# Edge list of 192 places in three chunks with forward sums, node rows and mix in two halves, and part of the far histogram as signs on ScalarE

**Trace summary.** One profiled execution on the slowest core, in us unless ns is written; L12 is line 12 of the kernel. 1 busy time (PEld: TensorE's weight loads), 2 busy tenths in 40 slices (PEclk: granted clock), 3 DMA queues, 4 the chain that ended last, 5 costly groups with the idle time before them and its releaser, 6 DMA issues. The chain is left out here.

```text
span 1153.4 us, 10813 instructions
## 1 busy us (share of the span) xinstructions
PE 474.2 (41%) x3583; PEld 376.6 (33%) x3583; DVE 680.3 (59%) x2435; ACT 131.0 (11%) x247; POOL 202.8 (18%) x213
## 2 busy tenths in 40 slices
PE   6973536337218896779853501010058300000000
PEld 6663536236215444567753301010047300000000
DVE  5999999578767765577692300000001599991087
ACT  2310000033022322200110200000013000000011
POOL 0000000000000000100000777767700000003621
PEclk9996687759656997776755655555556555555555
DMA  6000000100000000000001111101100000002001
GB/s 142 1 1 1 1 1 1 39 2 4 2 1 1 1 1 1 20 1 1 1 1 24 20 10 10 10 9 9 10 1 1 1 0 0 0 0 113 9 0 36
DMA packets 30498, 14.11 MB, mean 12 GB/s; under 512 B 25289, under 2 KB 30025, under 8 KB 30033
## 3 DMA queue, kind: packets, MB, share of 16 engines
q1 hardware_dynamic: 21376, 9.89, 3.3%
q0 software_dynamic: 6144, 2.37, 2.4%
q10 hardware_dynamic: 2904, 0.98, 0.6%
HBM read 8.51 MB, written 4.72 MB: 11 GB/s over the span
## 5 line engine op out<-in xcount | busy, mean ns | idle before, releaser
L1848 POOL DMA_INDIRECT gathered<-node_table,list_src_i x160 | 151.8, 949 | 53.9 <-issue 53.9
L1894 DVE TENSOR_TENSOR expert_out<-bank,e_b 128x512 f32<-128x512 f32 x16 | 11.1, 692 | 246.8 <-issue 106.3
L434 PE MATMUL bank<-dst_one_hot 128*128 128x128 bf16 x1024 | 74.0, 247 | 67.2 <-DVE dst_one_hot L497 67.2
L434 PEld LDWEIGHTS bank<-dst_one_hot 128*128 128x128 bf16 x1024 | 72.7, 114 | 68.9 <-DVE dst_one_hot L497 68.9
L1882 PE MATMUL bank<-e_w,segment_rows 128*128 128x64 f32 x256 | 47.2, 367 | 95.6 <-issue 53.1
L1882 PEld LDWEIGHTS bank<-e_w,segment_rows 128*128 128x128 f32 x256 | 46.1, 281 | 100.5 <-issue 56.3
L497 DVE TENSOR_SCALAR dst_one_hot<-dst_hi 128x256 bf16<-128x256 bf16 x512 | 75.5, 403 | 1.1 <-ACT edge_keys_then_tokens L379 1.0
L1869 PE MATMUL bank<-h_features,e_w 64*128 64x512 f32 x64 | 28.7, 937 | 113.3 <-ACT segment_rows L1908 92.1
L497 DVE TENSOR_SCALAR dst_one_hot<-dst_lo 128x256 bf16<-128x256 bf16 x512 | 74.7, 413 | 0.0
L1854 POOL DMA_INDIRECT node_rows<-segment_table,segment_end_i x32 | 30.2, 943 | 226.2 <-DMA segment_table<-segment_rows 216.7
L1869 PEld LDWEIGHTS bank<-h_features,e_w 64*128 64x128 f32 x64 | 13.6, 287 | 124.2 <-ACT segment_rows L1908 95.4
(11 more groups left out here) (407 smaller groups left out, 1100.0 us busy)
## 6 DMA issues: line engine op xcount, KB each, us to landing
segment_table<-segment_rows SPq DMA_DIRECT2D x1, 3072.0 KB, 8.7
gathered<-node_table,list_src_i POOLq DMA_INDIRECT x160
dst_one_hot<-in_L_ffn_edge_index SPq DMA_DIRECT2D x2, 1024.0 KB, 6.8
out_dram<-edge_keys_then_tokens SPq DMA_DIRECT2D x4, 256.0 KB, 3.6
images<-in_x SPq DMA_DIRECT2D x2, 441.0 KB
images<-in_x ACTq DMA_DIRECT2D x2, 441.0 KB
e_w<-in_L_ffn_W SPq DMA_DIRECT2D x6, 128.0 KB
node_rows<-segment_table,segment_end_i POOLq DMA_INDIRECT x32
```

The costliest lines, as they stand in the source:

```text
L434: ins = pe.matmul(G.bank[0][:, 0:P], hot[u][:, b, 0:64, i:i + PAIR], hot[u][:, b, 64:P, i:i + PAIR], start=False, stop=True, skip_group_ch ...
L1848: pool.indirect_dma_start(Gt[:, j, :], None, A["table"], bass.IndirectOffsetOnAxis(ap=G.src_i[:, j:j + 1], axis=0)).then_inc(gat, 16)
```

**Starting point.**

| | before |
|---|---|
| median of 3 runs | 1154.71 us (1154.5 to 1162.88) |
| profiled execution | 1155.28 us, span 1153.4 us |
| VectorE busy | 680.3 us, 59% |
| TensorE matmuls busy | 474.2 us, 41% |
| GpSimd busy | 202.8 us, 18% |
| ScalarE busy | 131.0 us, 11% |
| mean granted TensorE clock | 0.653 of full |

**Computes.**

```python
src = concatenate([edge_index[0], arange(M)]); dst = concatenate([edge_index[1], arange(4096)])
e = leaky_relu(a_src[src] + a_dst[dst], 0.2)          # 4 heads, 262144 edges
ee = exp(e - segment_max(e, dst)[dst])
alpha = ee / (segment_sum(ee, dst)[dst] + 1e-16)
agg = segment_sum(h[src] * alpha[:, :, None], dst) + b_gat
scores = layernorm(agg, g, b).reshape(M, 4, 4).mean(1)
top, idx = top_k(scores, 2); w = softmax(top)
out = sum over e of gate_e * (gelu(x @ W1[e] + b1[e]) @ W2[e] + b2[e])
h = layernorm(h + out)
```

**Change tried.** The low digit's one-hots for its 24 highest values become signs of (digit - value + 0.5), made by ScalarE; VectorE turns the signed sums back into counts once at the end. The list has 192 places in three chunks of 64. Per chunk, VectorE takes a running maximum forward and sums that are scaled down whenever the maximum rises; the backward scan is gone. Nodes are found by a bf16 one-hot of the list, which also spreads the own scores by multiply and add into PSUM. The list work and chunk 0 stand ahead of the copies of the experts' output on VectorE, chunks 1 and 2 behind them. Node rows, merge, gates and mix run in two halves, in the same block as the experts, with the last quarter of the mix on GpSimd. The experts' first layer uses two pairs of PSUM banks instead of three, and its output a buffer of its own. The code for earlier passes over long lists is a loop jumped over when there is one pass.

```diff
-BIN_BITS = 18
+BIN_BITS = 19
...
+SIGNS = 24
+HOTS = 64 - SIGNS
...
-PART = 256
+PART = 192
+MAX_PASSES = -(-NEDGE // PART)
+CW, NCH = 64, PART // 64
+NH = 2
...
+                def signs_of(q):
+
+                    if q >= 2:
+                        act.wait_ge(used_s, q - 1)
+                    x = lo[:, q * W:(q + 1) * W].rearrange("p (b i) -> p b i", i=RUN)
+                    for k in range(SIGNS):
+                        ins = act.activation(hot[q % 2][:, :, 64 + HOTS + k, :], x, ACT.Sign, bias=edge[:, k:k + 1])
+                    ins.then_inc(signs_s, 1)
...
-                    for half_of, at in ((hi, 0), (lo, 64)):
+                    for half_of, at, values in ((hi, 0, 64), (lo, 64, HOTS)):
                         x = half_of[:, q * W:(q + 1) * W].rearrange("p (b i) -> p b i", i=RUN)
-                        for v in range(64):
+                        for v in range(values):
...
+                o.mark(dve.tensor_copy(by_lo[:, :, 0:HOTS], by_pair[:, :, 0:HOTS]))
+                o.mark(dve.tensor_copy(signs[:, :, 0:SIGNS], by_pair[:, :, HOTS:64]))
+                o.then(dve.tensor_reduce(by_hots[:, :], by_pair[:, :, 0:HOTS], AX_X, ALU.add))
+
+                o.then(dve.scalar_tensor_tensor(out=signs[:, :, SIGNS], in0=by_hots[:, :], scalar=-2.0,
+                                                in1=signs[:, :, 0], op0=ALU.mult, op1=ALU.subtract))
+                o.then(dve.tensor_tensor(by_lo[:, :, HOTS:64], signs[:, :, 0:SIGNS], signs[:, :, 1:SIGNS + 1],
+                                         ALU.subtract))
+                o.then(dve.tensor_scalar(by_lo[:, :, HOTS:64], by_lo[:, :, HOTS:64], 0.5, None, ALU.mult))
...
-                    sp.wait_ge(rows_s, k + 1)
-                    sp.dma_start(A["ends"].rearrange("(p s) f -> p s f", p=P), R[:, :, :]).then_inc(rows_out, 16)
+                    for j in range(NCH):
+                        c = slice(j * CW, (j + 1) * CW)
+                        sp.wait_ge(rows_s, k * NCH + (j + 1))
+                        sp.dma_start(A["ends"].rearrange("(p s) f -> p s f", p=P)[:, c, :], R[:, c, :]
+                                     ).then_inc(rows_out, 16)
...
-                                                ).then_inc(ends_in, 16)
+                                                ).then_inc(ends_in[c // H2], 16)
+                pool.wait_ge(gates_s, NH)
+                mix(pool, Steps(pool, own_p), LG - 1)
+                pool.sem_inc(by_pool, 1)
...
-                        if n >= 3:
-                            pe.wait_ge(gelu_s, 2 * (n - 3) + u + 1)
-                        pe.matmul(G.bank[2 * (n % 3) + u][:, :], W1[r, e, :], G.hT[r, g * TILE:(g + 1) * TILE], start=True,
+                        if n >= 2:
+                            pe.wait_ge(gelu_s, 2 * (n - 2) + u + 1)
...
+                hidden(0)
+                weights(last, 0)
+                for g in range(1, NG):
+                    hidden(g)
+                for j in range(1, NCH):
+                    weights(last, j)
+                rescale(last, 0)
+                gate(0)
+                for g in range(2):
+                    act.wait_ge(mix_s, g + 1)
+                    squares(g)
+                rescale(last, 1)
+                root(0)
+                gate(1)
+                act.wait_ge(mix_s, 3)
+                squares(2)
+                act.wait_ge(by_pool, 1)
+                squares(3)
+                root(1)
...
+                f.then(dve.tensor_tensor(
+                    at_node[:, :, :].rearrange("p c (n i) -> p c n i", i=2),
+                    loc_b[:, :].rearrange("p (n i) -> p n i", i=2).unsqueeze(1).to_broadcast([P, NC, PART // 2, 2]),
+                    nodes[:, :, :].unsqueeze(2).to_broadcast([P, NC, PART // 2, 2]), ALU.is_equal))
+                left = PART // 2
+                f.then(dve.tensor_tensor(halves[:, :, :], at_node[:, :, 0:left], at_node[:, :, left:PART], ALU.add))
+                while left % 4 == 0:
+                    left //= 2
+                    f.then(dve.tensor_tensor(halves[:, :, 0:left], halves[:, :, 0:left], halves[:, :, left:2 * left],
+                                             ALU.add))
+                f.then(dve.tensor_reduce(counted[:, :], halves[:, :, 0:left], AX_X, ALU.add))
...
+                for c in range(NC):
+                    for h in range(HEADS):
+                        to, score = own_score[h // 2][:, h % 2, :], G.tab[:, c, 20 + h:21 + h]
+                        if c == 0:
+                            f.mark(dve.tensor_scalar(to, at_node[:, c, :], score, None, ALU.mult))
+                        else:
+                            f.mark(dve.scalar_tensor_tensor(out=to, in0=at_node[:, c, :], scalar=score, in1=to,
+                                                            op0=ALU.mult, op1=ALU.add))
                     f.wait()
-                    for i in range(3):
-                        f.mark(dve.scalar_tensor_tensor(out=lr[i][:, :, :], in0=lr[i][:, :, :], scalar=0.2,
-                                                        in1=lr[i][:, :, :], op0=ALU.mult, op1=ALU.max))
-                    f.wait()
-                    for i in range(2):
-                        f.mark(dve.tensor_tensor(zz[:, i, :, :], lr[i][:, :, :], lr[2][:, :, :], ALU.subtract))
-                    f.wait()
-                    dve.sem_inc(nd_s, 1)
-                    f.then(dve.tensor_copy(m_run[:, :, :], m_new[:, :, :]))
-                    dve.wait_ge(ne_s, step + 1)
-                    f.mark(dve.tensor_tensor(den[:, :, :], den[:, :, :], zz[:, 0, :, :], ALU.mult))
-                    f.mark(dve.tensor_tensor(lr[0][:, :, :], N[:, :, 16:20], zz[:, 1, :, :], ALU.mult))
-                    f.mark(dve.tensor_tensor(agg[:, :, :].rearrange("p c (h e) -> p c h e", e=4),
-                                             agg[:, :, :].rearrange("p c (h e) -> p c h e", e=4),
-                                             per_node(zz[:, 0, :, :], 4), ALU.mult))
-                    f.then(dve.tensor_tensor(t16[:, :, :].rearrange("p c (h e) -> p c h e", e=4),
-                                             N[:, :, 0:16].rearrange("p c (h e) -> p c h e", e=4),
-                                             per_node(zz[:, 1, :, :], 4), ALU.mult))
-                    f.mark(dve.tensor_tensor(den[:, :, :], den[:, :, :], lr[0][:, :, :], ALU.add))
-                    f.then(dve.tensor_tensor(agg[:, :, :], agg[:, :, :], t16[:, :, :], ALU.add))
-
-                merge(o, 0)
-                for n in range(2 * NT):
-                    keep_experts(dve, n)
-                n = passes(dve)
-                m = dve.value_load(G.groups[0:1, 0:1], min_val=1, max_val=fold)
-                with dve.Fori(0, n) as k:
-                    f = Steps(dve, own, k * PER)
-                    with dve.If(k > 0):
-
+                for i in range(2):
+                    f.mark(dve.tensor_copy(AD[:, 2 * i:2 * i + 2, :], own_score[i]))
+                f.wait()
...
+            def rows_of_chunk(dve, f, k, j, count):
+
+                c, c0 = slice(j * CW, (j + 1) * CW), j * CW
+
+                def so_far(x, start):
+
+                    return start if j == 0 else x[:, c0 - 1:c0]
+
+                dve.wait_ge(gat[j], k * (16 * CW) + count)
+                src = Gt[:, c, 16:20].rearrange("p n h -> p h n")
+                for h in range(HEADS):
+                    f.mark(dve.tensor_tensor_scan(MF[:, h, c], mc[:, c], src[:, h, :], so_far(MF[:, h, :], -BIG),
+                                                  ALU.add, ALU.max))
+                f.mark(dve.tensor_tensor(AS[:, :, :], src, AD[:, :, c], ALU.add))
+                f.wait()
+                f.mark(dve.tensor_tensor(MA[:, :, 1 + c0:1 + c0 + CW], MF[:, :, c], AD[:, :, c], ALU.add))
+                f.mark(dve.scalar_tensor_tensor(out=AS[:, :, :], in0=AS[:, :, :], scalar=0.2, in1=AS[:, :, :], op0=ALU.mult,
+                                                op1=ALU.max))
+                f.mark(dve.tensor_copy(R[:, c, 20:24].rearrange("p n h -> p h n"), MF[:, :, c]))
+                f.wait()
+                now, last = MA[:, :, 1 + c0:1 + c0 + CW], MA[:, :, c0:c0 + CW]
+                f.then(dve.scalar_tensor_tensor(out=now, in0=now, scalar=0.2, in1=now, op0=ALU.mult, op1=ALU.max))
+                f.mark(dve.tensor_tensor(E[:, 0, :, :], AS[:, :, :], now, ALU.subtract))
+                f.then(dve.tensor_tensor(E[:, 1, :, :], last, now, ALU.subtract))
+                f.then(dve.tensor_tensor(E[:, 1, :, :], E[:, 1, :, :], mc[:, c].unsqueeze(1).to_broadcast([P, HEADS, CW]),
+                                         ALU.add))
+                dve.sem_inc(dif_s, 1)
+                dve.wait_ge(w_s, k * NCH + (j + 1))
+                f.then(dve.tensor_tensor(R[:, c, 0:16].rearrange("p n (h e) -> p n h e", e=4),
+                                         Gt[:, c, 0:16].rearrange("p n (h e) -> p n h e", e=4),
```

(176 more changed lines are left out.)

318 lines of the change are left out of this document (138 added, 180 removed).

**After the run.** New time over old: 0.8843, so faster.

| | before | after |
|---|---|---|
| median | 1155.57 us (10 runs) | 1020.52 us (10 runs, 1017.12 to 1027.59) |
| ratio after / before | | 0.8843, 95% interval 0.8811 to 0.8876 |
| profiled execution, its span | 1155.28, 1153.4 us | 1027.61, 1025.8 us |
| VectorE busy | 680.3 us | 609.4 us |
| ScalarE busy | 131.0 us | 216.2 us |

The kernel is 135 us faster. One execution of the kernel before took 1207.01 us, far above its others, and the ratio leaves it out; that is why it is not exactly 1020.52 / 1155.57. The landmarks of the two traces say where the time went. Each time is in us from the start of the span. The profiled execution of the kernel after, 1027.61 us, is about 7 us longer than the median, so its last row shows 127.6 and not 135.

What follows compares the result with a forecast made beforehand. VectorE was taken to limit the histogram, GpSimd's 160 gathers (about 200 us) the graph stage. 800 + 87 + 25 + 96 = 1008 us, or 1069 if the stall holds VectorE; forecast 1040, 8 in 10 between 1000 and 1085.

Steps and rivals of the forecast that it cites:

- 1008 us: Whole kernel: the time if VectorE does the list and chunk 0 during the gathers, 800 + 87 + 25 + 96.
- 1069 us: Whole kernel: the time if the stall that held VectorE before holds it again, putting 61 us more behind the gathers.
- Does the stall of the gathers' time hold the list work too?: Graph stage: whether VectorE, stalled during GpSimd's gathers before, can do list and chunk 0 then; otherwise 61 us more.
- Gathers end near 800 us: Graph stage: GpSimd's 160 gathers still hold it about 200 us and end near 800 us.
- 35 us ahead of them: Before the gathers: the time kept says was taken off, 25 us for the histogram and 10 for the sort.
- The histogram: Histogram stage: 192 one-hots move to ScalarE, about 28 us leave VectorE, turning signs into counts costs some 3 us.
- The shorter sort: List sort: 24 rounds over 192 places instead of 32 over 256 take about 16 us, so 10 us less.
- Experts in 87 us: Behind the gathers: the 87 us term in the sum 800 + 87 + 25 + 96; before, experts were put at 80 us.
- Two chunks behind the experts in 25 us: Edge work on VectorE: a chunk of 64 costs about 13 us, and two still stand behind the experts, 25 us.
- Own scores: List work on VectorE: the fused form is 128 operations of 192 elements, about 0.22 us each, 28 us.
- First rows after 27 us, the rest 69 us: Tail: first-half node rows need 16 gathers, 27 us instead of 50.7; the rest about 69, half the mix covering second-half gathers.
- the sort's term: List sort: the 10 us saving predicted from fewer, shorter MAX8 and MATCH_REPLACE8 rounds, which took 13.7 and 13.1 us.

**Why the prediction was right.**

The forecast was 1040 us within 1000 to 1085; 1020.5 us was measured. The 1040 was a point between two cases, 1008 us if the list work fits beside the gathers and 1069 us if it does not; the first came true, so the mechanism was right, and the small distance to 1040 is in part luck. **The main cause of the gain is that the list work and the first chunk of edges now run while GpSimd gathers.** With that work put back behind the experts, and nothing else changed, the kernel took 1082.9 us, 66 us more than the changed kernel, which stands at 1017.1 us by the same measure. The cheaper form of the same work (one-hots and PSUM sums instead of compare, multiply and add, forward scans of 192 places instead of both ways over 256) is the second part: by the traces 94 us at the same place instead of 135.4, 41 us. The signs on ScalarE gave 18 us: with one value made by signs instead of 24 the kernel took 1034.8 us. The tail behind the last scan, with node rows, merge, gates and mix in two halves, took 101.8 us instead of 109.6, 8 us. 66 + 41 + 18 + 8 is 133, of 133 measured beside these runs (1150.2 - 1017.1). When the first half had to wait for all node rows the kernel lost 12 us (1029.6), not 8: without the early start the tail of the new form is 111.0 us long, more than the 109.6 of before. No run separates the shares of the two pairs of PSUM banks, of the shared block and of the smaller writes.

Point by point:

- *Does the stall of the gathers' time hold the list work too?* All of the list work and chunk 0 fitted, slowly. Alone they need about 69 us (94 less two chunks of 12.7); beside the gathers they took 167 us, 644.8 to 811.7, and were done before the last gather. I had read from the trace of before that the other engines hardly move (VectorE 2.08 us busy of 130). But VectorE stood still there because it had nothing else to do than to copy what TensorE made, 32 TensorE instructions each 44.8 us. Both engines in fact went at some 1.4 us an instruction. The list work has few enough instructions for that: 77 came before the slow pace set in, and the other 103 took 135 us.
- *Gathers end near 800 us.* This was the worst term: 830.5 us in the profiled execution, 819 and 822 us in two others; before, it was 836.6 us. I had taken off 35 us ahead of them. The histogram gave 15 us, not 25: 26.8 us left VectorE, but it then waited 10.1 us for TensorE, which waited for ScalarE's signs. The shorter sort gave nothing where I had counted 10: it fell from 26.8 to 16.8 us, and VectorE's wait for TensorE at the copies inside that stretch rose from 5.7 to 14.9 us. From the first normalised tokens of that stage to the node table it took 145.6 us before, and with the short sort 145.5, 145.4 and 145.4 us in three executions and 150.8 us in two others, the profiled one of the kernel after among them.
- *Experts in 87 us.* Too much: I had put 80 us for them before, and there they ended 68 us behind the last gather (836.6 to 904.7). After, it was 68 us again (830.5 to 898.8): 21 us until VectorE could take the fourth of TensorE's 16 results, and 47 for the other twelve. This error of 19 us hid most of the one above.
- *Two chunks behind the experts in 25 us.* 25.2 us measured (898.8 to 924.0). Own scores cost more than put, 0.35 us an operation and not 0.22; during the gathers this did not count. The list work before I had put at 118 us; it was 135.4 us, but that figure entered no term of the sum.
- *First rows after 27 us, the rest 69 us.* 25.2 us, and 76.6. While the second half is gathered, VectorE again does an instruction each 1.4 us: merge, gates and half the mix took 38 us, but 27 us when nothing was gathered beside them.

Added up in the profiled execution, the four terms 800 + 87 + 25 + 96 = 1008 came out as 830.5 + 68.3 + 25.2 + 101.8 = 1025.8 us.

Two waits of VectorE for TensorE in the kernel before, from 455 to 620 us, had been left out of the sort's term (total us, times, longest):

```profile
DVE state_x L1633 <- PE bank L1487: 8.1, 5, 3.9
...
DVE xb L1664 <- PE bank L1532: 5.7, 4, 4.7
```

and after, where the second has grown by what the sort gave up:

```profile
DVE xb L1716 <- PE bank L1584: 14.9, 4, 4.7
DVE state_x L1685 <- PE bank L1539: 12.9, 6, 3.6
```

The step that failed, inside a forecast that held, is thus the subtraction of 35 us ahead of the gathers. It took busy time saved on VectorE for time saved, and the runs showed 15 to 18 us from the histogram and nothing from the sort, since waits for TensorE took the place of what was saved. The other wait, 8.1 us before, grew to 12.9 us here, but not in every execution: with the list put back it was 8.1 us again.

**What to carry to other kernels.**

A long run of transfers that GpSimd must issue one by one is a place to put work of other engines, even where the trace shows them nearly idle: look whether they idle for lack of work that can go ahead alone. At 1.4 us for an instruction that is itself 0.3 to 0.4 us long, few large instructions should do better there than many small ones; no run here tried this. Before counting saved busy time, look at the waits of that engine in the same stage: here the wait for TensorE grew by 9.2 us when the sort gave up 10. Work put beside gathers wins less than the gathers it hides (9 of 20 us here by the traces, 12 by the times).

**What the runs showed of the hardware.**

While GpSimd issued its indirect gathers, one each 1.25 us, VectorE got one instruction through each 1.4 us, though its operations were not longer: 0.42 us each in both. A first stretch went at full speed: in four traces with the list work beside the gathers the pace began 50.5 to 51.1 us after the first gather, on TensorE in the kernel before after 22 us, and on VectorE beside the gathers of node rows after 27 us. TensorE had the same pace in the kernel before. For each result it issues 32 instructions (16 matmuls with their weight loads), of which only the last raises a semaphore, and VectorE's copies of these results came 44.7 and 44.8 us apart, 1.4 us for each instruction. With the list work put back behind the experts it was the same:

```profile
717.00 0.69 DVE L2290 TENSOR_TENSOR expert_out<-bank,e_b 128x512 f32<-128x512 f32 x1 [44.11 <-remote]
761.80 0.69 DVE L2290 TENSOR_TENSOR expert_out<-bank,e_b 128x512 f32<-128x512 f32 x1 [44.11 <-issue]
```

It is therefore not the number of semaphore updates in the program that sets it. With 64 gathers instead of 160 the pace ended 6 us after the last gather, and the kernel was 95 us faster. After all 160 it could last longer: with the list work put back, VectorE could take TensorE's next result only 24 us after the last gather (843.1 against 819.1 us).

A lack of instructions does not look like the reason either: the four operations after each wait follow each other without a gap. These are the DMA queues of the kernel after from 660 to 840 us:

```profile
q0 software_dynamic: 4384, 1.69, 14.2%
q1 hardware_dynamic: 144, 0.79, 1.0%
q14 instruction: 3, 0.02, 0.1%
```

The columns are packets, MB and the share of the 16 DMA engines' time. 3 packets of instructions came in 180 us, while the gathers filled 14.2% of the DMA engines' time. The Trainium skill's page "Runtime: NRT & Kernel Launch", section "Instruction fetch mechanics", says that instructions come in blocks by DMA and that a taken branch out of the current blocks waits for one. That would be a few long stops; the trace has even steps of 1.4 us instead. What the engines queue for beside the gathers no run here shows. Nor does one show whether the recording of instructions for the profile has a part in it: every execution of the changed kernel and of the edited ones has its recorded span and clock, and none was timed without.
